# MoE, norms and convolution merged into one stage over three blocks of tokens, and softplus in one operation

**Trace summary.** The page is one execution under the profiler, slowest core; times in us unless marked ns, Lnnn a source line. Parts: engine busy times, 40 slices in busy tenths (PEclk is TensorE's granted clock), DMA queues, the critical chain, the costliest instruction groups (busy, mean ns, idle before and its releaser), DMA issues.

```text
span 831.0 us, 16113 instructions; the slowest of 8 cores (823.2 to 831.1 us)
## 1 busy us (share of the span) xinstructions
PE 743.0 (89%) x5728; PEld 527.1 (63%) x5728; DVE 587.3 (71%) x1011; ACT 624.7 (75%) x1184; POOL 440.1 (53%) x274
## 2 busy tenths in 40 slices
PE   6266699996698679999999999999999999999985
PEld 2133466654465247777777777777777777777764
DVE  1699521116675888888888888888888888888442
ACT  4667574545633668988899888998889988899853
POOL 0877101121466687566675668556865576665310
PEclk9689989999599999999999999999999999999996
DMA  7930100003600001001200031002100110000000
GB/s 210 298 107 0 51 0 1 1 0 129 175 1 27 32 2 52 2 1 34 92 13 1 2 84 53 2 1 83 55 1 2 51 29 2 2 2 2 2 1 17
DMA packets 13970, 33.59 MB, mean 40 GB/s; under 512 B 3244, under 2 KB 5836, under 8 KB 12260
## 3 DMA queue, kind: packets, MB, share of 16 engines
q1 hardware_dynamic: 13892, 32.57, 12.9%
HBM read 28.04 MB, written 4.52 MB: 39 GB/s over the span
## 4 chain that ended last, share of the span: by engine, by line
PE 70%; DVE 10%; issue 7%; POOL 6%; ACT 5%; DMA 1%; SPq 1%; DVEq 0%; POOLq 0%; ACTq 0%
PE banks L1297 12%; PE banks L1064 12%; PE banks L1209 7%; PE banks L1275 7%; PE banks L1159 6%; PE banks L1358 5%; PE banks L489 4%; PE banks L475 4%; DVE h L383 3%; PE banks L1260 3%; PE banks L1389 2%; POOL conv_acc L827 1%; PE banks L129 1%; POOL qk_rot L1124 1%; DMA pick<-in_pick 1%
## 5 line engine op out<-in xcount | busy, mean ns | idle before, releaser
L1117 POOL TENSOR_TENSOR qk_rot<-qk_rot,rot_b 128x1024 f32<-128x1024 f32 x60 | 142.2, 2371 | 4.3 <-DVE rot_b L1111 4.3
L1244 POOL TENSOR_TENSOR prob<-prob,row_inv 128x1024 f32<-128x1024 f32 x30 | 57.1, 1904 | 159.6 <-DVE row_inv L1239 159.6
L1124 POOL TENSOR_TENSOR qk_rot<-qk_rot,rnorm 128x1024 f32<-128x1024 f32 x60 | 114.3, 1905 | 27.4 <-ACT rnorm L1088 27.4
L1297 PE MATMUL banks<-y_t,w_vo 128*128 128x128 f32 x960 | 127.8, 277 | 0.6 <-ACT y_t L1030 0.5
L1297 PEld LDWEIGHTS banks<-y_t,w_vo 128*128 128x128 f32 x960 | 118.0, 191 | 15.8 <-issue 13.3
L1064 PE MATMUL banks<-w_qk,x_a 128*128 128x512 f32 x240 | 122.8, 614 | 3.8 <-DVE rot_b L1111 3.6
L1110 DVE TENSOR_TENSOR qk_rot<-banks,rot 128x512 f32<-128x512 f32 x120 | 82.9, 691 | 23.6 <-ACT qk_sq L1070 20.5
L1070 ACT ACTIVATE qk_sq<-banks 128x512 f32<-128x512 f32 x120 | 71.7, 597 | 24.8 <-PE banks L1064 20.5
L1111 DVE TENSOR_TENSOR rot_b<-banks,rot 128x512 f32<-128x512 f32 x120 | 81.7, 681 | 0.0
L1363 ACT ACT_TABLE_LOAD x60 | 77.0, 1283 | 1.0
L1159 PE MATMUL banks<-ident,qk_rot 128*128 128x128 f32 x480 | 73.2, 276 | 2.7 <-issue 1.4
(11 more groups left out here) (188 smaller groups left out, 1436.3 us busy)
## 6 DMA issues: line engine op xcount, KB each, us to landing
w_qk<-in_w_qk SPq DMA_DIRECT2D x6, 1024.0 KB, 6.1
vo_mem<-vo_out SPq DMA_DIRECT2D x8, 512.0 KB, 4.5
w_vo<-vo_mem SPq DMA_DIRECT2D x4, 1024.0 KB, 6.0
wv_t<-in_wv_t SPq DMA_DIRECT2D x12, 256.0 KB, 5.4
w_o<-in_w_o SPq DMA_DIRECT2D x12, 256.0 KB, 6.2
w_up<-in_w_up SPq DMA_DIRECT2D x1, 2048.0 KB
w_dn<-in_w_dn SPq DMA_DIRECT2D x1, 2048.0 KB
w<-in_w SPq DMA_DIRECT2D x6, 341.0 KB, 3.4
```

The costliest lines, as they stand in the source:

```text
L1117: nc.gpsimd.tensor_tensor(both, both, rot_b[:, side * INNER:(side + 1) * INNER], ALU.add).then_inc(S["rope%d" % side], 1)
L1124: nc.gpsimd.tensor_tensor(heads, heads, rnorm[:, u, side * HEADS:(side + 1) * HEADS].unsqueeze(2).broadcast_to([P, HEADS, DH]), ALU.mult). ...
L1297: ins = nc.tensor.matmul(out_bank(u, 6)[:, 0:BLK], w_vo[:, layer % 2, HP * r + hp, :], y_t[:, i, :], start=(i == 0), stop=(i == HEADS - 1))
```

**Old kernel.**

| | us |
|---|---|
| median of 3 runs | 836.01 (834.3 to 849.93) |
| the profiled execution | 833.4 |
| its span, slowest core | 831.1 |
| spans of the 8 cores | 823.2 to 831.1 |

**Task.**

```python
x = L0_attn_u                                     # (4, 1024, 128), f32
x = x + layernorm(ssm(layernorm(x)))              # selective scan, 16 states, dt = softplus(x W + b)
x = x + layernorm(moe(layernorm(x)))              # 8 experts, 128 -> 512 -> 128, GELU, top 2
x = x + layernorm(dynamic_conv(layernorm(x)))     # 31 taps by softmax, 16 heads
x = x + layernorm(six_layers(layernorm(x)))       # local attention and gated FFN

# moe: every expert for every token, then the two best weighed
h = gelu(einsum('eud,bsd->bseu', w_up, x) + b_up); y = einsum('edu,bseu->bsed', w_down, h) + b_down
out = sum over the top two of y * softmax(top logits)
# dynamic_conv: out[t] = sum over tap k of softmax(x[t] w_lin)[head, k] * x[t - 30 + k]
```

**Modification.**

- Softplus is one ScalarE activation per bank, with its table loaded by hand; the product `dt * u` is halved between GpSimd and VectorE. The second `layer_vo` part moves into the scan's first steps. The chain of the logarithm's series goes.
- The MoE, the norm and residual after it, the norm before the convolution, the convolution, and the norm, residual and norm after that are one stage. It goes over three chunks of tokens, 256, 256 and 128. Each engine has one straight list of steps that mixes the experts of a chunk with norms and convolution of an earlier chunk. A third normed copy `x_c` is kept, so that the convolution does not write over the MoE's input.
- Eight `layer_vo` parts stand in that list, all after the last expert.
- The hidden units of an expert use two banks in pairs, one bank takes the expert's output (three for the first three experts) and one the spread gates. VectorE copies the spread gates, in place of ScalarE.
- ScalarE's tables are loaded by hand: 8 loads of the GELU set and 8 of the exponential set.
- Taps go in pairs (256 tokens) or fours (128 tokens), 512 columns to a product. GpSimd sums most of them; TensorE sums none of the first chunk, six groups of the second and three of the third. The division by the softmax's sum is moved to the end: the reciprocal of the sum is put as a 32nd "tap" behind the 31, and `closed` multiplies the total by it.

```diff
-        for c in range(NCH):
-            act.wait_ge(S["a_dt_mm"], c + 1)
-            at = slice(c * BANK, (c + 1) * BANK)
-            nc.scalar.activation(e_abs[:, at], bank[c][:, :], ACT.Abs,
-                                 bias=avec[:, N_ST:N_ST + 1]).then_inc(S["a_abs"], 1)
...
+        act.preload_act_table_set("softplus")
...
+            nc.scalar.activation(dt[:, at], bank[c][:, :], ACT.Softplus, bias=avec[:, N_ST:N_ST + 1]).then_inc(S["a_dt"], 1)
+        act.preload_act_table_set("natural_log_exp_and_others")
...
-        softplus_dve(dve, ch, DVE_PART).then_inc(S["a_dt"], 1)
+        nc.vector.tensor_tensor(dtu[:, second], dt[:, second], u_all[:, second], ALU.mult).then_inc(S["a_dtu"], 1)
...
+CHUNKS = [(0, 2), (2, 2), (4, 1)]
+EARLY = 3
+PRODS = 4
+GROUPS = [16, 16, 8]
+TO_PE = [(), (2, 5, 8, 11, 13, 15), (2, 5, 7)]
...
+    def up(pe, i, h):
+        c, e = divmod(i, EXPERTS)
+        need(pe, S["b_hid"], 2 * (i - 1) + h + 1)
+        for jj in range(2):
+            j = 2 * h + jj
+            ins = nc.tensor.matmul(bank[h][:, jj * MOST:jj * MOST + width(c)], w_up[:, e, j * P:(j + 1) * P],
+                                   x_a[:, cols(c)], start=True, stop=True)
+        ins.then_inc(S["b_up_mm"], 1)
...
+    def gate_keep(dve, i):
+        c = i // EXPERTS
+        dve.wait_ge(S["b_gate_mm"], i + 1)
+        need(dve, S["b_part"], i - 1)
+        nc.vector.tensor_copy(gate_b[:, i % 2, 0:width(c)], bank[3][:, 0:width(c)]).then_inc(S["b_gate"], 1)
...
+    def products(dve, c, g):
+        t, n, live = group_at(c, g), width(c), live_taps(c, g)
+        dve.wait_ge(S["v_tap_mm"], t + 1)
+        freed(dve, c, g)
+        whole = x_c[:, PAD + first_block(c) * P + g * per_group(c) - (TAPS - 1):][:, 0:n]
+        moved = bass.AP(whole.tensor, whole.offset, [whole.ap[0], (1, live), (1, n)])
+        ins = nc.vector.tensor_tensor(prod[:, slot(c, g), 0:live * n].rearrange("p (g t) -> p g t", t=n), moved,
+                                      tap_bank(c, g)[:, 0:live * n].rearrange("p (g t) -> p g t", t=n), ALU.mult)
...
     def scalar(act):
...
+        gelu(act, 9, 0)
+        gelu(act, 9, 1)
+        square(act, 3, 0)
+        exp_set(act)
+        root(act, 3, 0)
+        gelu_set(act)
+        gelu(act, 10, 0)
+        gelu(act, 10, 1)
+        square(act, 4, 0)
+        gelu(act, 11, 0)
+        gelu(act, 11, 1)
+        exp_set(act)
+        root(act, 4, 0)
+        gelu_set(act)
+        gelu(act, 12, 0)
...
-            for stage, vo in ((moe_stage, 3), (conv_stage, 5)):
...
+                parts.append(after(mix_stage(nc, k, dram, normed), done))
```

More of the change, by code:

```diff
@@ L404, in gpsimd @@
     def gpsimd(pool):
[L405 to L410, removed]
+        pool.wait_ge(S["a_dt"], 1)
+        first = slice(0, BANK)
+        nc.gpsimd.tensor_tensor(dtu[:, first], dt[:, first], u_all[:, first], ALU.mult).then_inc(S["a_dtu_pool"], 1)
+        pool.wait_ge(S["a_dtu_pool"], 1)
+        pool.wait_ge(S["a_dtu"], 1)
         for n in range(N_ST):
@@ L478, in spread_gate @@
[L478 to L491, removed]
@@ new lines, in spread_gate, with down_bank, down @@
+    def spread_gate(pe, i):
+        c, e = divmod(i, EXPERTS)
+        if i == 0:
+            pe.wait_ge(S["b_gate_t"], 1)
+        need(pe, S["b_gate"], i)
+        nc.tensor.matmul(bank[3][:, 0:width(c)], pick8[:, e, :], gate_t[:, bare(c)], start=True,
+                         stop=True).then_inc(S["b_gate_mm"], 1)
+    def down_bank(i):
+        return bank[(2, 6, 7)[i] if i < EARLY else 2]
+    def down(pe, i):
+        c, e = divmod(i, EXPERTS)
+        if i >= EARLY:
+            pe.wait_ge(S["b_part"], 1 if i == EARLY else i)
+        pe.wait_ge(S["b_hid"], 2 * i + 2)
+        for j in range(UT):
+            ins = nc.tensor.matmul(down_bank(i)[:, 0:width(c)], w_dn[:, e, j, :], hid[:, i % 2, j, 0:width(c)],
+                                   start=(j == 0), stop=(j == UT - 1))
+        ins.then_inc(S["b_dn_mm"], 1)
@@ L558, in vector, with route_exp, gate_part, gate_turned @@
-    def vector(dve):
-        dve.wait_ge(*loaded)
+    def route_exp(act):
+        act.wait_ge(S["b_link"], 9)
+        nc.scalar.activation(top[:, 2, :], top[:, 2, :], ACT.Exp).then_inc(S["b_exp"], 1)
+    def gate_part(act, n):
+        act.wait_ge(*((S["b_rest"], n) if n else (S["b_gate_w"], 1)))
+        src = work[:, n - 1, :, :] if n else gate_w[:, :, :]
+        nc.scalar.activation(gate3[:, :, n, :], src, ACT.Copy).then_inc(S["b_gates"], 1)
+    def gate_turned(act):
+        act.wait_ge(S["b_gate_tr"], 1)
+        nc.scalar.activation(gate_t[:, :], k.bank_bf[5][0:3 * EXPERTS, 0:MAIN], ACT.Copy).then_inc(S["b_gate_t"], 1)
@@ new lines, in gelu @@
+    def gelu(act, i, h):
+        c, e = divmod(i, EXPERTS)
+        need(act, S["b_dn_mm"], i - 1)
+        act.wait_ge(S["b_up_mm"], 2 * i + h + 1)
+        for jj in range(2):
+            j = 2 * h + jj
+            ins = nc.scalar.activation(hid[:, i % 2, j, 0:width(c)], bank[h][:, jj * MOST:jj * MOST + width(c)], ACT.Gelu,
+                                       bias=evec[:, e, j:j + 1])
+        ins.then_inc(S["b_hid"], 1)
+    wide = lambda a: a.unsqueeze(2).broadcast_to([P, TB, EXPERTS])
@@ new lines, in gather @@
+    def gather(pool, i):
+        c, e = divmod(i, EXPERTS)
+        n = width(c)
+        pool.wait_ge(S["b_part"], i + 1)
+        need(pool, S["b_acc"], i - 1 if e == 1 else i)
+        first = part[:, (i - 1) % 2, 0:n] if e == 1 else acc[:, (e - 1) % 2, 0:n]
+        out = x_b[:, cols(c)] if e == EXPERTS - 1 else acc[:, e % 2, 0:n]
+        nc.gpsimd.tensor_tensor(out, first, part[:, i % 2, 0:n], ALU.add).then_inc(S["b_acc"], 2 if e == 1 else 1)
+    convolved = lambda c: (S["v_prod%d" % c], GROUPS[c])
@@ new lines, in square, with variance @@
+    def square(act, kind, c):
+        q, n = norm_at(kind, c), width(c)
+        act.wait_ge(S["m_cen"], q + 1)
+        nc.scalar.activation(k.nsq[:, bare(c)], norm_bank(kind)[:, 0:n], ACT.Square).then_inc(S["m_sq"], 1)
+    def variance(pe, kind, c):
+        q, n = norm_at(kind, c), width(c)
+        pe.wait_ge(S["m_sq"], q + 1)
+        nc.tensor.matmul(norm_bank(kind)[:, MOST:MOST + n], k.mean[:, :], k.nsq[:, bare(c)], start=True,
+                         stop=True).then_inc(S["m_var"], 1)
@@ new lines, in used, with taps @@
+    def used(c, g):
+        return S["v_prod%d" % c], g + 1
+    def taps(pe, c, g):
+        t = group_at(c, g)
+        if g == 0:
+            pe.wait_ge(S["v_wt"], 2 * (last_block(c) + 1))
+        if t < 2:
+            pe.wait_ge(S["b_part"], EARLY)
+        if t >= 2:
+            pe.wait_ge(*used(*group_of(t - 2)))
+        for i in range(per_group(c)):
+            tap = g * per_group(c) + i
+            ins = nc.tensor.matmul(tap_bank(c, g)[:, i * width(c):(i + 1) * width(c)], spread[:, tap % 2, :],
+                                   w_t[:, tap // 2, bare(c)], start=True, stop=True)
+        ins.then_inc(S["v_tap_mm"], 1)
@@ new lines, in made, with add_mm @@
+    def made(eng, c, g):
+        if g == GROUPS[c] - 1:
+            eng.wait_ge(S["v_last"], c + 1)
+        else:
+            eng.wait_ge(*used(c, g))
+    def add_mm(pe, c, g):
+        n, live = width(c), live_taps(c, g)
+        made(pe, c, g)
+        if g == TO_PE[c][0]:
+            pe.wait_ge(S["b_hid"], 2 * STEPS_ALL)
+            need(pe, S["v_total"], c - 1)
+        for i in range(live):
+            ins = nc.tensor.matmul(bank[1][:, 0:n], k.ident[:, :], prod[:, slot(c, g), i * n:(i + 1) * n],
+                                   start=(g == TO_PE[c][0] and i == 0), stop=(g == TO_PE[c][-1] and i == live - 1))
+        ins.then_inc(S["v_add_mm"], 1)
@@ new lines, in add @@
+    def add(pool, c, g):
+        order = [i for i in range(GROUPS[c]) if i not in TO_PE[c]]
+        at, n = order.index(g), live_taps(c, g) * width(c)
+        if at == 0:
+            return
+        made(pool, c, g)
+        if at == 1:
+            made(pool, c, order[0])
+            need(pool, S["v_folded"], c)
+            first = prod[:, slot(c, order[0]), 0:n]
+        else:
+            pool.wait_ge(S["v_add"], pool_groups(c, g))
+            first = tap_acc[:, 0:n]
+        nc.gpsimd.tensor_tensor(tap_acc[:, 0:n], first, prod[:, slot(c, g), 0:n],
+                                ALU.add).then_inc(S["v_add"], 2 if at == 1 else 1)
@@ new lines, in closed @@
+    def closed(dve, c):
+        n, g = width(c), GROUPS[c] - 1
+        dve.wait_ge(S["v_folded"], c + 1)
+        dve.wait_ge(S["v_last"], c + 1)
+        src = folded
+        if TO_PE[c]:
+            dve.wait_ge(S["v_add_mm"], pe_groups(c, GROUPS[c]))
+            nc.vector.tensor_tensor(total[:, 0:n], folded[:, 0:n], bank[1][:, 0:n], ALU.add).then_inc(S["v_total"], 1)
+            dve.wait_ge(S["v_total"], sum(bool(t) for t in TO_PE[:c + 1]))
+            src = total
+        last = per_group(c) - 1
+        nc.vector.tensor_tensor(x_b[:, cols(c)], src[:, 0:n], tap_bank(c, g)[:, last * n:(last + 1) * n],
```

(516 more changed lines are left out.)

571 lines of the change are left out of this document (223 added, 348 removed).

**Estimate beforehand.** The scans bound the state loop, unchanged; TensorE bounds the MoE, and its work of about 125 us is the merged stage's floor. Softplus saves 11 us and the merged stage 22: 836 - 11 - 22 = 803 us, range 788 to 820.

**Outcome.**

| | before | after |
|---|---|---|
| median | 835.64 us | 798.76 us |
| slowest core's span, profiled execution | 831.1 us | 796.7 us |

A forecast was written before the change was run, and what follows sets the result against it.

The forecast's parts named there:

- Softplus in one activation saves 11 us: From the softplus chain's first activation to the first scan: 21.8 us today, 11 us afterwards, about 11 us saved.
- The merged stage takes 147 us: 125 of TensorE's work, 12 of stalls among the experts, 10 of a last chain: From first routing matmul to the layers: 169 us today, about 147 after, 22 us saved.
- the 12 us of stalls by table loads on ScalarE: Merged stage: some 16 loads of 1.28 us between GELUs, with only two hidden buffers to cover them, cost 12 us.
- TensorE's work in the stage falls from 147 to 125 us, 10 of them additions by the identity: First routing matmul to the layers: fewer identity additions and a better clock leave about 125 us as floor.
- Taking the additions off TensorE lowers the time: Merged stage: most additions by the identity go, some 10 us of TensorE's work, lowering its floor.
- The clock should hold better: Merged stage: TensorE's clock, 0.84 in the convolution before, should hold better, helping reach about 125 us of work.
- The strongest counter-case, 822 us: Merged stage: GELU/exponential switches idle TensorE 3 us each and lower its clock; stage 165 us or more, kernel about 822.

**Why the prediction was right.**

Forecast were 803 us, between 788 and 820; measured were 798.8, against 835.6 before. The main cause is the one it named: work of the first block of tokens (norms, softmax, products and sums of taps) runs on VectorE, GpSimd and ScalarE while TensorE does the experts. The same operations on the same blocks, sorted so that all experts come first, took 832.2 us, although 12 of 16 table loads fell away; interleaved they take 798.8. The order alone is worth 33.5 us. In the sorted kernel GpSimd's first sum of taps starts at 213.08 us, in the interleaved one at 176.87. The 33.5 us hold what the better clock of the interleaved order gives, an estimated 11 us at most (see below).

Taken apart by runs, the change reads: 834.8 us before; 825.0 with the new scan stage alone; 832.2 with the merged stage's operations but in sequence; 798.8 interleaved. So the new operations, run one stage after the other, make the kernel 7.2 us slower, and the order then gains 33.5. The time came out right as the sum of misses both ways: the softplus saved about 1 us less than forecast, the merged stage 6 us more.

Point by point:

- **Softplus in one activation saves 11 us.** With the scan stage alone changed the kernel was 9.8 us faster, so the term is near. From the start of the chain to the first scan 12.7 us are left, not 11: the sum had one copy of B where two precede the first scan, and three bf16 copies where ScalarE makes six. In the trace the first scan starts 9.6 us earlier, the last one 8.9 and the scan's output is written 7.4 us earlier on the slowest core. The last 1.5 us are lost at a granted clock of 0.50, at which TensorE's eight closing matmuls took 4.28 us.
- **The merged stage takes 147 us: 125 of TensorE's work, 12 of stalls among the experts, 10 of a last chain.** It took 141.0: 131.2 busy, no idle time among the experts, and 9.8 idle, almost all of it after 189 us. The first two terms missed, in opposite directions. The third has the right size partly by luck: 4.5 of the 9.8 us fall between 189 and 206 us, where the chain of waits runs through GpSimd's sums for the first block, and not through the last block's convolution and norms.
- **The failing step is the 12 us of stalls by table loads on ScalarE.** In the trace TensorE is busy for 55.0 us of the 55 from 119 to 174 us and waits for nothing from the first expert to the last, with 16 loads of 1.28 us on ScalarE over the stage: at each switch it had queued matmuls left. The slack is thin, though: with one more load at each of the 16 places the kernel took 812.5 us, 13.7 more, or 0.86 us a load, and TensorE waited 8.7 us for ScalarE's GELUs. So the mechanism of the term exists, and with the 16 loads of the change it did not yet act; the prediction could have read that only by setting ScalarE's work at each switch against TensorE's queued matmuls. What the 16 loads cost elsewhere was not measured by taking them away.
- The Trainium skill ("ScalarE: Activation LUTs", section "What ACT_TABLE_LOAD costs") gives 1283 ns for the load and about 1380 ns for a drain, 2.66 us per switch. The load agrees with this trace (1283 ns). The drain does not show here: the load at 18.49 us follows an activation that ended at 18.47, it ends at 19.77, and the next activation starts at 19.78. By the page's sum the 16 switches would be an estimated 43 us; the trace decides, 20.5 us.
- **TensorE's work in the stage falls from 147 to 125 us, 10 of them additions by the identity.** It fell to 131.2. The additions fell from 24.6 to 8.7 us of busy time, more than forecast; all the rest together fell by 0.2 us. The other 12 us of the forecast were left to a better clock and did not come: the clock was better, but three blocks in place of two need more and smaller matmuls: the experts' two products rose from 78.1 us (256 matmuls) to 82.1 us (384), the spreading of gates from 4.7 to 6.2 us, while the spreading of taps fell from 16.2 to 14.5 us, though it is 96 matmuls in place of 62. After:

```profile
L475 PE MATMUL banks<-x_a,w_up 128*128 128x256 f32 x128 | 33.1, 401 | 0.0
...
L497 PE MATMUL banks<-moe_hid,w_dn 128*128 128x256 f32 x128 | 30.9, 384 | 0.0
...
L475 PE MATMUL banks<-x_a,w_up 128*128 128x128 f32 x64 | 9.5, 283 | 0.1
...
L497 PE MATMUL banks<-moe_hid,w_dn 128*128 128x128 f32 x64 | 8.7, 279 | 0.0
...
L801 PE MATMUL banks<-conv_prod,ident 128*128 128x256 f32 (+1 forms) x44 | 8.7, 331 | 0.0
```

- **Taking the additions off TensorE lowers the time.** For the last nine groups it does not: with these moved to GpSimd too the kernel took 814.1 us, 15 us more. The other additions had been moved to GpSimd by the change, and from 174 to 206 us its sums are the largest part of what the stage waits for.
- **The clock should hold better.** It did, 0.98 over the stage in place of 0.91, but a better clock alone bought no time. With matmuls added to the sorted kernel whose results nobody reads, its clock rose from 0.61 to 0.89 in the worst window, and the time stayed at 832.9 us. Up to an estimated 11 us can't be excluded, as 11.2 us of those matmuls stood on the chain of waits themselves.
- **The strongest counter-case, 822 us,** was that each table switch leaves TensorE without work for 3 us and only the softplus's gain is left. No such wait was seen: the only wait of TensorE that the trace lists from 97 to 192 us is 1.7 us before the routing, for a copy of `w_vo`.

What stays open is how the 7.2 us of the sequential arrangement come about beyond the experts, which took 85.3 us in it and 82.0 before.

**What to carry to other kernels.**

When one stage fills TensorE and the next is a chain over other engines, cut the tokens into blocks and write each engine's list so that the chain of block one runs beside the work of block two. The gain is the part of the chain that no longer stands alone, not the work saved. Here the first sum of taps came 31 us after the experts' end in sequence, and 15 us before it when interleaved, while the experts ended 9 us later: 36 us. A kernel that does the same operations in sequence is the test for it. Then look at which engine the chain passes to once the full engine lets go: here GpSimd with its 1.27 us sums, and with nine of them more on GpSimd, in place of TensorE, the kernel took 15 us longer.

**What the runs showed of the hardware.**

- When each table load was written twice in a row, 32 were written and 16 were in the trace, and the time stayed the same (798.57 us). With a different table as the first of each pair all 32 were there, 1.283 us each, back to back.
- A sum of 128x512 in f32 took GpSimd 1.27 us, and in a row of them one started every 1.41 us, while VectorE's product of that size, with one side in PSUM, took 0.68 us. The Trainium skill ("GPSIMD Engine Reference", section "4.1 Engine selection") puts GpSimd at about twice VectorE's time for elementwise work on two inputs; by these rows it is 1.9 times.
- TensorE's granted clock was 0.61 in 30.6 us in which it was busy for 14.6, and 0.89 in a stretch as long in which it was busy for 24.2. The kernel's time was 832.2 us with the first and 832.9 us with the second.
